# Token ids and distances as a few rows that PE spreads, LayerNorm's last step on DVE, residual products ahead of the first layer

## The chip, the cores and the metric

One Trainium2 chip, eight cores. Every core runs the same program on an eighth of the batch (4 of 32 sequences of 256 tokens) with the same weights; the cores exchange nothing. The metric is the device time in microseconds of the slowest core.

## The reference, cut to what matters

A small language tower: a chunked token mixer, then linear attention with decay, then a mixture of experts. The change touches the first part and one table of the second.

```python
chunks = x.reshape(B, n_chunks, 8)                     # 8 tokens a chunk, 64 words
h = emb[chunks] + pos                                  # word + place in the chunk
local = h + gelu(ln(h) @ lw1 + lb1) @ lw2 + lb2
hmsg = local.mean(axis=2) @ pool_w + pool_b            # first state of a chunk
for _ in range(3):                                     # three rounds over 5 neighbours
    hmsg = ln(hmsg + update(messages(hmsg)))
logits = ln(local + hmsg @ bc_w + bc_b) @ head_w
...
mask = where(t >= e, exp(-slope * (t - e)), 0)         # decay in a block of 128, per head
q_dec = exp(-slope * t)
```

## The kernel before

`local` depends only on the word (64) and its place in the chunk (8), so the kernel makes a table of 512 rows once, and picks from it with 0/1 matrices (`onehot`). The table lies as 128 partitions (64 words, twice) by 4 places. Each core then computes: the table and its mean-pooled part (to the first `hT`, the state of its 128 chunks), three rounds, the rows of all tokens, attention and experts in two halves. Each engine has its program written out by hand in the order it runs; engines wait for each other by semaphores.

The opening, up to the first `hT`, is what is touched:

- SP (L331) issues the loads in one queue: `words` (word vectors and the place vectors, spread over partitions), `small` (identity, biases, slopes, and the distances that the decay tables are made of: `S_DIFF`, `S_NEGC`), the first half of `towerw` (first layer, `pool_w`, `lw2`), the token ids twice, each copied onto 64 partitions, the rest of `towerw`, `consts`.
- DVE (L999) clears `idle`, adds words and places to `htab` (L1039), takes the statistics; POOL raises them to the power -0.5 (`rstd_t`, L1398); DVE copies the transposed table `hcols` out of PSUM (L1052) before and after it writes the normalized `xt` (L1058), then `w2p`, `onehot` (L1069) and constants up to `gh` (L1077).
- PE (L361) runs products on `idle` that nobody reads (`keep_warm`, L366), transposes `htab` by products with the identity (eight instructions, as fp32 takes two), runs four more warm-ups, transposes `xt` (L385), forms `lw2 @ pool_w` (the fold, into `B_FOLD`), the first layer on `lnT`, the residual part of the pooled table (`hcols` by `pool_w`), and the second layer folded with the pooling (`w2p` by `g1`). Then come small products, the pick by `onehot`, and `hT` on ACT.
- ACT (L796) makes the eight decay tables and two others by exp from `small`, loads gelu's table, scales the transposed `xt` to `lnT`, and applies gelu.
- POOL (L1384) writes `pick` over the place of the ids, so it waits for `onehot`.

Time lines name instructions by their line; every product but the transposes is issued by the helper `mm` (L364), every activation by the helper on L799.

## Time and profile before

| | us |
|---|---|
| three runs, median (lowest to highest) | 119.75 (119.72 to 119.88) |
| the profiled execution, its own time | 120.21 |
| its span on the slowest core, 5 | 118.7 |
| spans of the eight cores | 115.7 to 118.7 |
| PE, DVE, ACT, POOL busy on core 5 | 106.6, 67.2, 66.2, 41.2 |

The span runs from a core's first to its last instruction; the execution's time adds what lies around it. In time lines a row is a run of like instructions: start, length, engine, line, what is written and read, their number, and in brackets the idle time ahead and what ended it. The length of a row of matmuls includes the last one's way through the array, so the pace of a run is read from the start of the next row. The clock column of the windows reads 1.00 in the first microseconds of all cores, before any change of the clock was recorded; the pace of the products is what shows the clock there.

### The profile page before, as it was taken

How to read it: one execution, taken by the hardware profiler on the slowest of the kernel's cores; microseconds unless marked ns; L12 is line 12 of the kernel's file. 1: busy time of each engine (PE TensorE's matmuls, PEld its weight loads, DVE VectorE, ACT ScalarE, POOL GpSimd, SP SyncE). 2: the span in 40 equal slices, each digit the busy share in tenths (PEclk: the TensorE clock that was granted, in tenths of full speed). 3: DMA queues.
4: the chain of work that ended last, by engine and by line, in shares of the span. 5: the costliest groups of instructions: out<-in, count | busy, mean ns of one | idle time of the engine just before them, and what ended most of it. 6: DMA issues, size and time to landing. Idle time of an engine off the chain costs nothing.

```text
span 118.7 us, 2806 instructions; the slowest of 8 cores (115.7 to 118.7 us)
## 1 busy us (share of the span) xinstructions
PE 106.6 (90%) x841; PEld 59.7 (50%) x841; DVE 67.2 (57%) x204; ACT 66.2 (56%) x160; POOL 41.2 (35%) x56
## 2 busy tenths in 40 slices
PE   3689997999899898999994999997999999899992
PEld 1177997779687643445552452543344232243371
DVE  1471522053255539899857479961865599365341
ACT  5099647549463593485175577415677756457500
POOL 7351521030110167388504004700480298007500
PEclk9999999999999999999999599999999999999999
DMA  1993019993000000000000000000000000000011
GB/s 28 263 270 139 0 8 240 210 182 101 0 6 0 0 0 0 6 3 3 6 3 0 0 0 6 0 0 0 6 3 0 0 0 0 6 0 3 0 44 44
DMA packets 1774, 4.68 MB, mean 39 GB/s; under 512 B 224, under 2 KB 736, under 8 KB 1632
## 3 DMA queue, kind: packets, MB, share of 16 engines
q1 hardware_dynamic: 1760, 4.51, 15.2%
q8 instruction: 7, 0.11, 0.4%
q14 instruction: 7, 0.06, 0.2%
HBM read 4.24 MB, written 0.26 MB: 38 GB/s over the span
## 4 chain that ended last, share of the span: by engine, by line
PE 67%; DVE 10%; issue 7%; POOL 5%; ACT 4%; DMA 4%; DVEq 0%; SPq 0%; ACTq 0%; POOLq 0%
PE PS L364 63%; DMA sm<-in_small 4%; POOL rstd_f L1398 2%; ACT hT L799 2%; DVE mtok L1261 1%; DVE rw L1258 1%; PE PS L638 1%; ACT square L799 1%; POOL rstd_a L1398 1%; DVE rw L1256 1%; POOL rstd_u L1398 1%; PE PS L526 1%; PE PS L509 1%; DVE rmax L1252 1%; POOL rstd_c L1398 1%
## 5 line engine op out<-in xcount | busy, mean ns | idle before, releaser
L799 ACT ACTIVATE gring<-PS,sm 128x512 f32<-128x512 f32 x36 | 22.9, 682 | 12.8 <-PE PS L364 12.8
L364 PE MATMUL PS<-gring,w_sb 128*64 128x512 f32 x72 | 19.4, 616 | 0.5 <-DVE yacc L1284 0.5
L364 PE MATMUL PS<-idle 128*128 128x128 f16 (+2 forms) x111 | 17.6, 304 | 1.9 <-DVE idle L1036 1.9
L364 PE MATMUL PS<-xs,w_hi 128*128 128x512 f16 x36 | 14.3, 396 | 0.0
L364 PE MATMUL PS<-xs,w_lo 128*128 128x512 f16 x36 | 14.1, 393 | 0.0
L364 PEld LDWEIGHTS PS<-idle 128*128 128x128 f16 x111 | 9.2, 105 | 7.2 <-issue 4.4
L364 PEld LDWEIGHTS PS<-xs,w_hi 128*128 128x128 f16 x36 | 3.5, 98 | 12.2 <-issue 9.9
L1197 DVE TENSOR_TENSOR probs<-PS,decay 128x512 f32<-128x512 f32 x12 | 7.7, 680 | 2.1 <-PE PS L364 2.1
L1444 POOL TENSOR_TENSOR probs<-probs,decay 128x512 f32<-128x512 f32 x4 | 5.1, 1271 | 9.9 <-ACT probs L799 9.8
L1398 POOL TENSOR_TENSOR rstd_c<-ve_c,minus_half 128x2 f32<-128x2 f32 x4 | 2.8, 706 | 12.0 <-DVE ve_c L1028 12.0
L1459 POOL TENSOR_TENSOR yacc<-yacc,ytmp 128x512 f32<-128x512 f32 x3 | 3.8, 1269 | 8.4 <-DVE ytmp L1293 8.4
L1398 POOL TENSOR_TENSOR rstd_u<-ve_u,minus_half 128x1 f32<-128x1 f32 x3 | 1.7, 554 | 14.3 <-ACT square L799 14.3
L364 PEld LDWEIGHTS PS<-gring,w_sb 128*64 128x64 f32 x72 | 3.7, 134 | 4.2 <-issue 3.1
L799 ACT ACTIVATE square<-PS,eps_col 128x128 f32<-128x128 f32 x11 | 3.9, 375 | 2.7 <-PE PS L364 2.5
L799 ACT ACTIVATE qk_hi<-PS 128x512 f16<-128x512 f32 x8 | 4.2, 599 | 2.1 <-PE PS L364 2.0
L364 PE MATMUL PS<-probs,vx 128*32 128x128 f32 x128 | 5.4, 279 | 0.0
L799 ACT ACTIVATE xs<-PS 64x256 f16<-64x256 f32 (+1 forms) x6 | 2.7, 446 | 4.5 <-PE PS L638 2.3
L1110 DVE TENSOR_TENSOR pre<-PS,a_sb 128x128 f32<-128x128 f32 x12 | 2.7, 283 | 4.3 <-ACT a_sb L799 4.3
L799 ACT ACTIVATE o<-PS 64x256 f32<-64x256 f32 x4 | 1.5, 378 | 6.3 <-PE PS L364 6.3
L1272 DVE COPY mb<-PS 128x512 f32<-128x512 f32 x4 | 2.7, 689 | 4.0 <-PE PS L364 4.0
L364 PEld LDWEIGHTS PS<-xs,w_lo 128*128 128x128 f16 x36 | 3.6, 99 | 2.1
L364 PE MATMUL PS<-pre,w2u 128*128 128x128 f32 (+4 forms) x30 | 4.5, 290 | 0.0
(203 smaller groups left out, 231.2 us busy)
## 6 DMA issues: line engine op xcount, KB each, us to landing
w_raw<-in_w SPq DMA_DIRECT2D x2, 576.0 KB, 9.7
tw<-in_towerw SPq DMA_DIRECT2D x1, 608.0 KB, 7.0
w_sb<-in_w SPq DMA_DIRECT2D x1, 576.0 KB, 11.7
wa<-in_attnw SPq DMA_DIRECT2D x1, 388.0 KB, 6.4
words_sb<-in_words SPq DMA_DIRECT2D x1, 320.0 KB, 3.5
tw<-in_towerw SPq DMA_DIRECT2D x1, 320.0 KB, 6.5
cst<-in_consts SPq DMA_DIRECT2D x1, 272.0 KB, 7.1
ids_sb<-in_ids SPq DMA_DIRECT2D x2, 128.0 KB, 5.6
```

What stands on the lines that cost most here:

```text
L364: return nc.tensor.matmul(o, lhsT, rhs, start=start, stop=stop, skip_group_check=True)
L509: nc.tensor.transpose(PS[:, B_TRN, 0:NCHUNK], rtok[:, :], ident).then_inc(s("t_T"), 1)
L526: i = nc.tensor.transpose(PS[0:D, t1_bank(h, c2), c2 * P:(c2 + 1) * P], xn[:, h, c2, :], ident)
L638: i = nc.tensor.transpose(PS[0:D, t2_bank(h, c2), c2 * P:(c2 + 1) * P], xn2[:, h, c2, :], ident)
L799: return nc.scalar.activation(o, i, f, **kw)
L1110: tt(pre[:, d, :], PS[:, B_NBR, N0 - d:N0 - d + NCHUNK], a_sb[:, :], ALU.add).then_inc(s("t_pre"), 1)
L1197: tt(probs[:, b, j, :].rearrange("p (a g c) -> p a g c", a=2, g=2), PS[:, score_bank(h, n), :].rearrange("p (a g c) -> p a g c", a=2, g=2) ...
L1252: ch.step(v.tensor_scalar(rmax[:, h, 3, :], rmax[:, h, 2, :], 1.0, None, ALU.add))
L1272: v.tensor_copy(mb[:, h, pr, :], PS[:, weight_bank(h, pr), :]).then_inc(s(f"m_loaded{h}{pr}"), 1)
L1398: g.tensor_tensor(rstd[key][:, cols], ve[key][:, cols], minus_half[:, cols], ALU.pow).then_inc(s("rstd_" + key), 1)
L1444: g.tensor_tensor(p, p, decay[:, 2 * j:2 * j + 2, :].rearrange("p (o g) c -> p o g c", o=1) .broadcast_to([P, 2, 2, CH]), ALU.mult).then_i ...
L1459: g.tensor_tensor(yacc[:, h, :], yacc[:, h, :], yraw(pr) if h == 0 else ytmp[:, pr % 2, :], ALU.add).then_inc(s("y_sum"), 1)
```

## The change

The ids come once as 8 rows of 128 chunks (`id_rows`), and a new input `rows8` brings 8 rows of 896 numbers (`r8`), both on ACT's queue. DVE casts the ids to fp32. PE spreads them over the 128 partitions by four products with a 0/1 selector (`R_SEL`), and makes the two tables of distances by two products; DVE reads these (with min 0) to `dist` and compares the spread ids in PSUM for `onehot`, in two instructions. `small` shrinks from 503 to 160 columns; `b_proj` and the expert biases move to `consts` (544 to 631 columns). Both `hcols` copies stand ahead of `xt`. DVE writes `lnT` instead of ACT. PE runs 4 warm-ups instead of 7 first, 2 instead of 4 behind the table products, 1 instead of 4 behind the transposes; the fold and the residual products stand ahead of the first layer. `B_FOLD` moves from bank 7 to 2, and the first layer's banks are changed. POOL no longer waits for `onehot`. ACT waits for `consts` at the first expert gelu.

```diff
@@
-S_ID, S_TB, S_COL, S_SLOPE, S_SCOL, S_BPROJ, S_B1, S_B2 = 0, 128, 143, 151, 159, 160, 224, 242
-S_DIFF, S_NEGC, S_END = 247, 375, 503
+S_ID, S_TB, S_COL, S_SLOPE, S_SCOL, S_END = 0, 128, 143, 151, 159, 160
+R_SEL, R_KEY, R_ONE, R_TIME, R_END = 0, 512, 640, 768, 896
...
-        B_SMALL, B_FOLD = 2, 7
+        B_SMALL, B_FOLD, B_DIST = 2, 2, 2
 
         def mlp_bank(f, k):
-            return (5, 2, 0, 4)[2 * k + f]
+            return (5, 0, 4, 2)[2 * k + f]
...
@@ SP
-            for o in range(2):
-                sp.dma_start(ids_sb[64 * o:64 * o + 64, 0:POS // 2, :].rearrange("p c n -> p (c n)"),
-                             ids[o * POS // 2 * NCHUNK:(o + 1) * POS // 2 * NCHUNK].partition_broadcast(64)
-                             ).then_inc(s("ld_ids"), 16)
...
@@ PE
-            keep_warm(6, 7, 512, True)
+            keep_warm(6, 4, 512, True)
+
+            pe.wait_ge(s("ld_rows"), 16)
+            mm(PS[:, B_DIST, 0:CH], r8[:, R_KEY:R_KEY + CH], r8[:, R_TIME:R_TIME + CH])
+            mm(PS[:, B_DIST, CH:2 * CH], r8[:, R_ONE:R_ONE + CH], r8[:, R_TIME:R_TIME + CH]).then_inc(s("dist_mm"), 1)
+            pe.wait_ge(s("id_f32_ready"), 1)
+            for k in range(4):
+                mm(PS[:, local_bank(k // 2), (2 + k % 2) * P:(3 + k % 2) * P], r8[:, R_SEL + k * P:R_SEL + (k + 1) * P],
+                   id_f32[:, :]).then_inc(s("id_mm"), 1)
...
-            keep_warm(6, 4, 512, True)
-
-            for k2 in range(2):
-                for k in (2 * k2, 2 * k2 + 1):
-                    pe.wait_ge(s("xt_ready"), k + 1)
-                    nc.tensor.transpose(PS[:, 4 * k2, k % 2 * P:(k % 2 + 1) * P], xt[:, k, :], ident).then_inc(s("xtT"), 1)
-                keep_warm(6, 2, 256, True)
+            keep_warm(6, 2, 512, True)
...
+            for k2 in range(2):
+                pe.wait_ge(s("hcols_ready"), k2 + 1)
+                for k in (2 * k2, 2 * k2 + 1):
+                    mm(PS[:, pool_bank(k2), k % 2 * P:(k % 2 + 1) * P], hcols[:, k, :], tw[:, T_PW:T_PW + P],
+                       start=k % 2 == 0, stop=False)
+                for k in (2 * k2, 2 * k2 + 1):
+                    pe.wait_ge(s("xt_ready"), k + 1)
+                    nc.tensor.transpose(PS[:, 4 * k2, k % 2 * P:(k % 2 + 1) * P], xt[:, k, :], ident).then_inc(s("xtT"), 1)
+            keep_warm(5, 1, 256, True)
+
             for k in range(2):
                 pe.wait_ge(s("lnT_ready"), k + 1)
                 for f in range(2):
+                    if k == 1 and f == 1:
+                        pe.wait_ge(s("w2p_ready"), 2)
                     mm(PS[:, mlp_bank(f, k), 0:256], tw[:, T_L1 + f * P:T_L1 + (f + 1) * P], lnT[:, k * 256:(k + 1) * 256]
                        ).then_inc(s("mlp1"), 1)
-                if k == 1:
-                    pe.wait_ge(s("w2p_ready"), 2)
-                pe.wait_ge(s("hcols_ready"), k + 1)
-                for c in (2 * k, 2 * k + 1):
-                    mm(PS[:, pool_bank(k), c % 2 * P:(c % 2 + 1) * P], hcols[:, c, :], tw[:, T_PW:T_PW + P],
-                       start=c % 2 == 0, stop=False)
...
@@ ACT
+            act.dma_start(r8[:, :], rows8).then_inc(s("ld_rows"), 16)
+            act.dma_start(id_rows[:, :], ids.rearrange("(c n) -> c n", c=POS)).then_inc(s("ld_ids"), 16)
...
-            for k in range(2):
-                act.wait_ge(s("xtT"), 2 * k + 2)
-                a(lnT[:, k * 256:(k + 1) * 256], PS[:, 4 * k, 0:256], bias=tb[:, B_LB:B_LB + 1],
-                  scale=tb[:, B_LG:B_LG + 1]).then_inc(s("lnT_ready"), 1)
...
@@ DVE
+            dve.wait_ge(s("ld_ids"), 16)
+            v.tensor_copy(id_f32[:, :], id_rows[:, :]).then_inc(s("id_f32_ready"), 1)
+            dve.wait_ge(s("dist_mm"), 1)
+            v.tensor_scalar(dist[:, :], PS[:, B_DIST, 0:2 * CH], 0.0, None, ALU.min).then_inc(s("dist_ready"), 1)
...
-            dve.wait_ge(s("ld_ids"), 32)
-            v.tensor_scalar(onehot[:, :, :], ids_sb[:, 0:POS // 2, :], sm[:, S_COL:S_COL + 1], None, ALU.is_equal
-                            ).then_inc(s("onehot_ready"), 1)
+            dve.wait_ge(s("id_mm"), 4)
+            for k in range(2):
+                v.tensor_scalar(onehot[:, 2 * k:2 * k + 2, :],
+                                PS[:, local_bank(k), 2 * P:4 * P].rearrange("p (c n) -> p c n", c=2), sm[:, S_COL:S_COL + 1],
+                                None, ALU.is_equal).then_inc(s("onehot_ready"), 1)
```

The beginning of PE's order before, from the warm-ups to the first product of the second layer (`r` below is `r8`, `id_f` is `id_f32`, `sm,htab` the table products, `tw,hcols` the residual products, `tw` alone and `sm,tw` the fold; one row may be several instructions):

```order
L364 MATMUL PS<-idle 128x512 x6
L364 MATMUL PS<-sm,htab 128x128 [waits ld_small,htab_ready]
L364 MATMUL PS<-sm,htab 128x128 x3
L364 MATMUL PS<-idle 128x512 x4
L385 MATMUL PS<-sm,xt 128x128 [waits xt_ready] x2
L364 MATMUL PS<-idle 128x256 x2
L385 MATMUL PS<-sm,xt 128x128 [waits xt_ready] x2
L364 MATMUL PS<-idle 128x256 x2
L364 MATMUL PS<-tw 128x128 [waits ld_mlp]
L364 MATMUL PS<-tw 128x128
L364 MATMUL PS<-sm,tw 128x1
```

The same place now:

```order
L364 MATMUL PS<-r 128x128 [waits ld_rows]
L364 MATMUL PS<-r 128x128
L364 MATMUL PS<-id_f,r 128x128 [waits id_f32_ready]
L364 MATMUL PS<-id_f,r 128x128 x3
L364 MATMUL PS<-sm,htab 128x128 [waits ld_small,htab_ready]
L364 MATMUL PS<-sm,htab 128x128 x3
L364 MATMUL PS<-idle 128x512 x2
L364 MATMUL PS<-tw 128x128 [waits ld_mlp]
L364 MATMUL PS<-tw 128x128
L364 MATMUL PS<-sm,tw 128x1
L364 MATMUL PS<-tw,hcols 128x128 [waits hcols_ready]
L364 MATMUL PS<-tw,hcols 128x128
```

Six products stand ahead of the table products, the first behind a wait for the rows; the fold has moved ahead of the transposes of `xt`, which follow the residual products. The first layer before:

```order
L364 MATMUL PS<-lnT,tw 128x256 [waits lnT_ready]
L364 MATMUL PS<-lnT,tw 128x256
L364 MATMUL PS<-tw,hcols 128x128 [waits hcols_ready]
L364 MATMUL PS<-tw,hcols 128x128
L364 MATMUL PS<-lnT,tw 128x256 [waits lnT_ready]
L364 MATMUL PS<-lnT,tw 128x256
L364 MATMUL PS<-tw,hcols 128x128 [waits w2p_ready,hcols_ready]
```

and now:

```order
L364 MATMUL PS<-idle 128x256
L364 MATMUL PS<-lnT,tw 128x256 [waits lnT_ready]
L364 MATMUL PS<-lnT,tw 128x256
L364 MATMUL PS<-lnT,tw 128x256 [waits lnT_ready]
L364 MATMUL PS<-lnT,tw 128x256 [waits w2p_ready]
L364 MATMUL PS<-w2p,g 128x128 [waits g1_ready]
```

No residual products stand between its four products any more. The beginning of DVE's order now (before, `htab` came right behind `idle`, one `hcols` copy stood behind `xt`, and `w2p` followed it):

```order
L1048 CAST id_f<-id_rows 8x128 [waits ld_ids]
L1050 TENSOR_SCALAR dist<-PS 128x256 [waits dist_mm]
L1053 TENSOR_TENSOR htab<-words_sb 128x256 [waits ld_words]
L1053 TENSOR_TENSOR htab<-words_sb 128x256
```

and behind the statistics:

```order
L1066 COPY hcols<-PS 128x256 [waits hcol_mm] x2
L1073 TENSOR_SCALAR xt<-htab,mv_t,rstd_t 128x128 [waits rstd_t] x4
L1078 TENSOR_SCALAR lnT<-PS,sm 128x256 [waits xtT] x2
L1081 COPY w2p<-PS 128x256 [waits w2p_mm]
L1083 TENSOR_TENSOR pbias<-PS,sm 128x1 [waits ld_small]
```

The table is made behind two new waits, for the ids and for the distance products; the `lnT` instructions stand between `xt` and `w2p`.

## Rows read from the trace of the kernel before

**Rows 1.** Cores: span and mean granted TensorE clock of three cores

```profile
core 0: 117.7 us, clock 0.986
...
core 3: 115.7 us, clock 1.000
...
core 5: 118.7 us, clock 0.986
```

**Rows 2.** Chain that ended last, core 5: start, length, what

```profile
1.06 0.37 SPq L333
1.48 4.59 DMA sm<-in_small
...
18.04 0.39 ACT hT L799
```

**Rows 3.** Timeline of PE, core 5: start us, us, engine, line, what

```profile
1.87 3.15 PE L364 MATMUL PS<-idle 128*128 128x512 f16 x7 [1.87 <-DVE idle L1036]
6.31 2.05 PE L364 MATMUL PS<-sm,htab 128*128 128x128 f32 x8 [1.29 <-DMA sm<-in_small]
8.15 1.91 PE L364 MATMUL PS<-idle 128*128 128x512 f16 x4
...
11.17 0.61 PE L364 MATMUL PS<-tw 128*128 128x128 f32 x4
...
11.76 1.11 PE L364 MATMUL PS<-lnT,tw 128*128 128x256 f32 x4
12.71 0.61 PE L364 MATMUL PS<-tw,hcols 128*128 128x128 f32 x4
13.15 1.03 PE L364 MATMUL PS<-lnT,tw 128*128 128x256 f32 x4
...
14.46 1.95 PE L364 MATMUL PS<-w2p,g 128*128 128x128 f32 x16
```

**Rows 4.** Timeline of DVE, core 5

```profile
4.62 0.76 DVE L1039 TENSOR_TENSOR htab<-words_sb 128x256 f32<-128x256 f32 x2 [2.90 <-DMA words_sb<-in_words]
...
7.61 0.42 DVE L1052 COPY hcols<-PS 128x256 f32<-128x256 f32 x1 [0.82 <-PE PS L364]
7.95 1.11 DVE L1058 TENSOR_SCALAR xt<-htab,mv_t,rstd_t 128x128 f32<-128x128 f32 x4
...
13.39 0.33 DVE L1077 TENSOR_SCALAR gh<-tw,sm 128x64 f32<-128x64 f32 x1
```

**Rows 5.** Timeline of ACT, core 5

```profile
10.59 1.19 ACT L799 ACTIVATE lnT<-PS,sm 128x256 f32<-128x256 f32 x2
```

**Rows 6.** Timelines of PE, core 0

```profile
5.58 2.05 PE L364 MATMUL PS<-sm,htab 128*128 128x128 f32 x8 [0.56 <-DVE htab L1039]
7.42 1.91 PE L364 MATMUL PS<-idle 128*128 128x512 f16 x4
```

**Rows 7.** Timeline of DVE, core 0

```profile
4.67 0.76 DVE L1039 TENSOR_TENSOR htab<-words_sb 128x256 f32<-128x256 f32 x2 [2.95 <-DMA words_sb<-in_words]
...
7.61 1.35 DVE L1058 TENSOR_SCALAR xt<-htab,mv_t,rstd_t 128x128 f32<-128x128 f32 x4 [0.31 <-POOL rstd_t L1398]
```

**Rows 8.** Timeline of ACT, core 0

```profile
17.01 0.38 ACT L799 ACTIVATE hT<-PS,pbias 128x128 f32<-128x128 f32 x1
```

**Rows 9.** Timeline of PE, core 3

```profile
5.41 2.05 PE L364 MATMUL PS<-sm,htab 128*128 128x128 f32 x8 [0.39 <-DVE htab L1039]
7.25 1.08 PE L364 MATMUL PS<-idle 128*128 128x512 f16 x4
```

**Rows 10.** Timeline of ACT, core 3

```profile
16.20 0.38 ACT L799 ACTIVATE hT<-PS,pbias 128x128 f32<-128x128 f32 x1
```

**Rows 11.** DMA issues, core 5: KB each, us from issue to landing

```profile
words_sb<-in_words SPq DMA_DIRECT2D x1, 320.0 KB, 3.5
tw<-in_towerw SPq DMA_DIRECT2D x1, 320.0 KB, 6.5
...
out<-xn SPq DMA_DIRECT2D x2, 64.0 KB, 1.6
```

More of the change, by code:

```diff
@@ L99, in settle, with build @@
         self.eng.wait_ge(self.sem, self.k if count is None else count)
-def build(nc, ids, words, small, consts, towerw, attnw, w1, w2, out):
+def build(nc, ids, rows8, words, small, consts, towerw, attnw, w1, w2, out):
     with ExitStack() as ctx:
@@ L804, in _ @@
             act.wait_ge(s("ld_small"), 16)
+            act.wait_ge(s("dist_ready"), 1)
             for hd in range(H):
[L807 removed]
+                i = a(decay[:, 2 * (hd % 4) + hd // 4, :], dist[:, 0:CH], ACT.Exp, scale=slope_bc[:, hd:hd + 1])
             i.then_inc(s("decay_raw"), 1)
@@ L1059, in _ @@
                                 ALU.subtract, ALU.mult).then_inc(s("xt_ready"), 1)
-            hcols_copy(1)
+            for k in range(2):
+                dve.wait_ge(s("xtT"), 2 * k + 2)
+                v.tensor_scalar(lnT[:, k * 256:(k + 1) * 256], PS[:, 4 * k, 0:256], tb[:, B_LG:B_LG + 1], tb[:, B_LB:B_LB + 1],
+                                ALU.mult, ALU.add).then_inc(s("lnT_ready"), 1)
             dve.wait_ge(s("w2p_mm"), 1)
@@ L1495, in _ @@
                 sum_unit(1, pr)
-_INS = ["ids", "words", "small", "consts", "towerw", "attnw", "w1", "w2"]
+_INS = ["ids", "rows8", "words", "small", "consts", "towerw", "attnw", "w1", "w2"]
 def shape_constants():
-    c = np.zeros((P, C_END), np.float32)
+    c = np.zeros((P, C_SHAPE), np.float32)
     c[:, C_CEN:C_CEN + P] = np.eye(P) - 1.0 / DT
@@ L1518, in shape_constants, with spread_rows @@
     return c
-def distances():
-    e, t = position(np.arange(CH))[:, None], position(np.arange(CH))[None, :]
-    return np.concatenate([-np.maximum(t - e, 0), np.broadcast_to(-t, (CH, CH))], axis=1).astype(np.float32)
+def spread_rows():
+    r = np.zeros((POS, R_END), np.float32)
+    r[:, R_SEL:R_SEL + 4 * P] = np.repeat(np.eye(POS).reshape(POS, 2, 4, 1), VOCAB, axis=3).transpose(0, 2, 1, 3).reshape(POS, -1)
+    r[0, R_KEY:R_KEY + CH] = position(np.arange(CH))
+    r[1, R_KEY:R_KEY + CH] = 1.0
+    r[1, R_ONE:R_ONE + CH] = 1.0
+    r[0, R_TIME:R_TIME + CH] = 1.0
+    r[1, R_TIME:R_TIME + CH] = -position(np.arange(CH))
+    return r
 def constant_columns():
@@ L1585, in laid_out @@
     arrays = {
-        "words": words, "consts": shape_constants(),
-        "small": np.concatenate([np.eye(P, dtype=np.float32), tb, constant_columns(), every(w["slopes"]), slope_col,
-                                 every(w["b_proj"]), np.stack(b1t, axis=1), b2, distances()], axis=1),
+        "words": words, "rows8": spread_rows(),
+        "consts": np.concatenate([shape_constants(), every(w["b_proj"]), np.stack(b1t, axis=1), b2], axis=1),
+        "small": np.concatenate([np.eye(P, dtype=np.float32), tb, constant_columns(), every(w["slopes"]), slope_col],
+                                axis=1),
         "towerw": np.concatenate([t["lw1"], t["pool_w"], t["lw2"].T, tiles(t["lw2"], 2), tiles(t["msg_w1"], 2),
```

24 lines of the change are left out of this document (15 added, 9 removed).

## The prediction

> **What bounds the kernel now.** I read the cores first. Core 5 is the slowest at 118.7 us, core 0 has 117.7 and core 3 has 115.7 [rows 1]. The metric is the slowest core, so the question is what makes core 5 late. The chain of waits of core 5 answers for its beginning: the issue of the first transfer, then 4.59 us until `small` has landed, then almost only TensorE up to the first hT, which ACT starts at 18.04 [rows 2]. The first hT starts at 17.01 on core 0 and at 16.20 on core 3 [rows 8, 10]. From there on every core does the same: 118.7 - 18.04 = 100.7 us, 117.7 - 17.01 = 100.7, and 115.7 - 16.20 = 99.5. So core 5 loses its time against core 3 in two places: 1.8 us ahead of hT, and 1.2 us later, where cores of mean clock 0.986 were slower than the one with 1.000 [rows 1]. The change touches only what stands ahead of hT; later work keeps its order.
>
> The timeline of PE shows why the cores differ there. The seven 512-column warm-up products of core 5 begin at 1.87 and take 3.15 us together, about 0.43 each, which is the 1.2 GHz level (at 2.4 GHz 512 columns last half that). The eight table products begin at 6.31, after an idle pause of 1.29 us, and the next instruction starts 1.84 later: 0.23 each. Four more warm-up products then still take 0.43 each. From 12.71 to 13.15 four products of the same 128-column form take 0.11 each: 2.4 GHz [rows 3]. On core 3, with a pause of 0.39, the four warm-up products behind the table products take 1.08 in all, so its clock rose at about 7.3. Core 0 paused 0.56, and there they take 1.91: its clock was still low at 9 [rows 6, 9]. The lateness is a late transfer and, through it, a late clock.
>
> **The change, part by part, on core 5's time line.** (1) *Rows.* Two small transfers go out on ACT's queue, which idled, and the ids' two leave SP's. What they take to land is not in this trace. The shortest transfer there is 1.6 us from issue to landing (64 KB stores); the longest reasonable is with the words, 3.5 us after an issue at 1.06 [rows 2, 11]. That is 2.7 to 4.6. I take 3.6: eight rows of 3.6 KB are nearer in size to the small store, but travel beside the words. The two issues stand ahead of ACT's table load; its next need is `small`, later.
>
> (2) *The four distance and eight id products.* Four warm-ups end at 1.87 + 4 x 0.43 = 3.6. The distance products are 4 instructions, the id products 8 (fp32 goes in two passes, as in the x8 of the table products). At 0.23 each [rows 3] they run 3.6 to 4.5 and 4.5 to 6.4. They stand where PE now pauses, so they replace 1.29 us of idling and three warm-ups. The cast of the ids on DVE is done before 4.5.
>
> (3) *DVE.* It reads the distances from PSUM before the table is made, 0.42 as the copy of `hcols` of the same width [rows 4]: 4.7 to 5.1. So the table starts at 5.1 instead of 4.62, 0.5 later; what waits for it is the normalization. On core 0, where only that counted, xt began 2.94 and ended 4.29 us behind the table's start [rows 7]: xt from 8.0 to 9.4 now. Both `hcols` copies go ahead of xt. If the second comes at 7.95, it ends at 8.35 and xt at 9.5.
>
> (4) *SP.* `small` has 80 KB instead of 251.5 and the ids' 256 KB are gone. The table products can't start before 6.4 anyway, so its landing (6.07 now) [rows 2] leaves the path; it can't cost anything unless later than 6.4. The first half of `towerw`, 6.5 us behind its issue now [rows 11], about 8.4, has 171 KB less ahead; I take 7.5. With no gain it would hold the fold 0.2.
>
> (5) *PE from the table products on.* They start at 6.4. I take core 3's clock, high from 7.3, since the pause is as short or shorter: 4 instructions at 0.23, 4 at 0.11, end 7.8. Two warm-ups at 0.22: 8.2. The fold, 0.59 as now (11.17 to 11.76): 8.8. Two pairs of residual products at 0.44 each and two pairs of transposes at about 0.22 each, and one 256-column warm-up: 10.2. The second pair of transposes needs xt at 9.5 and begins at 9.9.
>
> (6) *lnT on DVE.* ACT needed 1.19 for the two, behind its table load, from 10.59 [rows 5]. DVE does each in 0.42 right behind xt: 9.5 to 9.9, and the second at 10.4 to 10.8. The first layer so starts at 10.2. ACT's own work moves with `small` and is done before the first gelu's input, at about 10.7; at its present time it is just there.
>
> (7) *First layer.* Its two pairs of products start at 11.76 and 13.15, each with residual products behind it (12.71 to 13.15 is 0.44); all of it, to 14.46, is 2.70 [rows 3], so a pair of the first layer takes 0.87 to 0.95. Without the residual products it is 2 x 0.87 = 1.74: 10.2 + 1.74 = 11.9. The last product waits for `w2p` (10.8 + 0.42 + a little = 11.3), which comes before its turn at 11.5. From there to hT nothing changes: 18.04 - 14.46 = 3.58. hT at 15.5, 2.5 earlier on core 5, 1.5 on core 0, 0.7 on core 3.
>
> (8) *Work at no cost.* The compare of the ids becomes two reads of PSUM, 0.84 at most, behind w2p; `gh`, last of that row on DVE, starts at 13.4 now [rows 4] and then at about 12.7, needed by PE near 14.3. If that cover went, 0.4 would be lost. The gelu biases move to `consts`, needed 50 us later.
>
> **Sum.** The other bound of the clock on PE: a rise at 5.6 lets the words' chain decide and gives a first layer at 9.7, hT 15.0. A rise at 8.5 makes hcols end at 8.2, the first layer start at 11.0, hT 16.3. One core of eight will be near the late end, so I take 16.0 for the slowest: 2.0 less than 18.04. The profiled execution took 120.21; 120.21 - 2.0 = 118.2. The median of the runs shown, 119.75, stands 0.46 below it, as if their slowest core were less late, and part of this the new kernel can't gain again; I take off 0.1: **118.1 us**.
>
> A rule speaks against step 1. The Trainium skill (DMA: Bandwidth & Descriptors, "Issuing engines are not separate DMA queues") says that transfers issued by several engines run interleaved on the same 16 DMA engines and that a second issuing engine saves only issue time. By it the rows are not free of the words, and could land as late as they do. The trace has no issue on ACT's queue to test it; it bears on the first rival.
>
> **Rivals.** *A: the rows land with the words, at 4.6.* For it: both move at the same time. Against: 28 KB and 4 KB beside 320 KB. Then PE pauses 1.0 from 3.6, nearly core 5's 1.29 [rows 3], and DVE's wait for the distances holds the table until 6.0, 1.4 later than now: xt ends at 10.3, the first layer starts at 10.8 at best. If the clock also rises only at 10.6 as on core 5, the table products run 7.4 to 9.2, warm-ups to 10.1, fold and the rest to 12.4: hT = 12.4 + 1.74 + 3.58 = 17.7. Time 118.3 to 119.9, likeliest 119.6: no change. Chance 0.10.
>
> *B: slower, by the clock.* The twelve new products use 8 of 128 rows of the array, and three 512-column warm-ups are gone. If such products don't hold up the clock, PE stays at 1.2 GHz through everything up to the first layer: 32 instructions x 0.23 (4 + 8 + 8 + 4 + 8) = 7.4, warm-ups 1.1, transposes and the one-column products 1.1, so from 3.6 to 13.2, hT 18.5, time 120.7, or 120.2 beside the median. It decides where the first layer starts later than 12.7 (11.76 plus the 0.96 saved behind it). For it: core 0 kept 1.2 GHz after a pause of 0.56 only. Against: PE is issued work without a pause longer than 0.3. Chance 0.10.
>
> *C: the 1.2 us behind hT go too*, if no slow core meets the low clock there: 117.0. Against: two of the three cores of [rows 1] had it, and nothing there is changed. Chance 0.06. *D: the slowest core isn't late in the median runs*, so that only the 0.96 of step 7 and little else is gained: 118.8; it lies in the forecast's own spread.
>
> **Numbers.** Forecast 0.74, A 0.10, B 0.10, C 0.06. About 0.2% (0.24 us) is what a measurement of this kernel can tell from no change. Faster: 0.74 + 0.06 + 0.04 of A = 0.84; within: 0.05; slower: 0.10 and 0.01 of A. The forecast's own range runs from 117.4 (hT 15.3 on the slowest, rows near 3.0) to 118.9; C pulls the low end to 117.2 and A the high end to 119.3.
>
> **What would show it.** In the changed profile: ACT's queue lands the rows by 3.8; the table starts at about 5.1; the eight table products start at 6.4 without a pause over 0.3; 0.11 per product by 8.5 on all cores; the first layer starts at 10 to 11 with 1.74 behind it; hT at 15.0 to 16.3 on all cores; 99.5 or 100.7 behind it. Rows later than 4.3, or 0.23 per product past 9 us on a core, would make it wrong.

## The result, and the profile after

The changed kernel takes 122.91 us (median of four runs, 122.57 to 123.22) beside 119.73 for the kernel before on the same chip: ratio 1.0261, 95% interval 1.0208 to 1.0315. It is 3.2 us slower; 118.1 was forecast. All times and ratios leave out slow runs, in which a die's granted clock is lower or the time is over 1.5% above the kernel's fastest; ratios are to the kernel before, run beside it on the same chip. The profiled execution took 123.22. Its slowest core is 7, with a span of 121.7 against 118.7 before [rows 1].

Cores, span and mean granted clock:

```profile
core 0: 120.1 us, clock 0.998
...
core 5: 119.9 us, clock 0.983
...
core 7: 121.7 us, clock 0.984
```

ACT, core 7, the first hT:

```profile
19.28 0.38 ACT L808 ACTIVATE hT<-PS,pbias 128x128 f32<-128x128 f32 x1
```

That splits the loss of the slowest core. hT starts at 19.28 instead of 18.04 [rows 2]: 1.24 ahead of it, where a gain of 2.0 was forecast. And 121.7 - 19.28 = 102.4 behind it, where the comparable cores before had 100.7: 1.7 more. Both show on all cores. hT starts at 17.43 to 19.28 (before 16.20 to 18.04), and behind it stand 101.1 to 101.2 us on cores 0, 2 and 3 and 102.3 to 102.5 on the others, 1.7 above 99.5 and 100.7. The two values in each kernel differ by what is called *the dip* below: by the trace's clock records the granted clock of some cores falls to 0.5 once between 63 and 70 us, and those cores take 1.2 us longer.

The chain that ended last, core 7, start, length, what:

```profile
1.64 3.65 DMA id_rows<-in_ids
...
5.39 0.23 DVE id_f L1048
...
5.75 4.06 PE PS L364 x16
...
10.77 2.53 DVE xt L1073 x3
...
13.89 4.83 PE PS L364 x34
```

PE, core 7 (the columns of [rows 3]):

```profile
4.40 1.19 PE L364 MATMUL PS<-r 8*128 8x128 f32 x4 [0.67 <-DMA r<-in_rows]
...
5.75 2.04 PE L364 MATMUL PS<-id_f,r 8*128 8x128 f32 x8 [0.15 <-DVE id_f L1048]
...
7.72 2.08 PE L364 MATMUL PS<-sm,htab 128*128 128x128 f32 x8
...
9.59 1.06 PE L364 MATMUL PS<-idle 128*128 128x512 f16 x2
```

The table products, which answer to the second line of [rows 3], are due at 7.72 instead of 6.31 and all eight run at 0.23: (9.59 - 7.72) / 8. The two warm-ups behind them still take 0.43 each. By the trace's clock records TensorE rises to 2.4 GHz at 10.1 to 12.8 us on the eight cores; in the kernel before it did so at 5.0 to 10.8, on six of them by 7.4. In this document "the rise" is always the first such record of a core. It comes from one profiled execution of each kernel, on eight cores.

DVE and POOL, core 7:

```profile
9.05 0.42 DVE L1066 COPY hcols<-PS 128x256 f32<-128x256 f32 x1 [0.85 <-PE PS L364]
9.91 0.42 DVE L1066 COPY hcols<-PS 128x256 f32<-128x256 f32 x1 [0.43 <-PE PS L364]
10.25 3.05 DVE L1073 TENSOR_SCALAR xt<-htab,mv_t,rstd_t 128x128 f32<-128x128 f32 x4
```

```profile
11.33 1.89 POOL L1436 CAST ids_sb<-cst 128x2048 f16<-128x2048 f32 x1
```

xt starts 2.3 later than on core 5 before [rows 4], held by two copies that wait for PE. Then it takes 3.05 instead of 1.11, and the excess lies under a copy of POOL, the one into `pick` (the row names `ids_sb`, whose place `pick` takes). Cores 0 and 2 show the same (2.73 and 2.76), the other five 1.10 to 1.32.

Behind hT, the second half's normalization, DVE and then POOL, core 7:

```profile
85.97 0.23 DVE L1032 BATCH_NORM_AGGREGATE mv_c<-st_c 128x2 f32<-128x6 f32 x2
86.53 0.25 DVE L1032 BATCH_NORM_AGGREGATE mv_c<-st_c 128x2 f32<-128x6 f32 x2 [0.33 <-DVE mv_c L1032]
86.70 0.36 DVE L1038 TENSOR_SCALAR ve_c<-mv_c 128x2 f32<-128x2 f32 x2
87.12 0.75 DVE L1307 TENSOR_SCALAR g<-PS,cst 128x512 f32<-128x512 f32 x1
87.79 3.12 DVE L1172 TENSOR_SCALAR xn<-h_res,mv_c,rstd_c 128x64 f32<-128x64 f32 x4
```

```profile
88.31 2.55 POOL L1469 TENSOR_TENSOR g<-g,mb 128x512 f32<-128x512 f32 x2
```

DVE stands still for 0.33 between two groups of the same small instruction, and xn takes 3.12. On core 5 before, POOL's two multiplications stood apart, at 86.12 and 87.76 of 1.27 and 1.26, and xn took 1.93. So three things were to be explained: the late clock, xt, and the loss behind hT. The experiments take the last two first.

### The profile page after: what moved, and what is told of

It is laid out like the page before. It is cut to its first block, busy times and chain, and to the rows that moved or that the text cites. A ratio compares the mean times of both kernels' runs of the same rounds, so it can differ in the third digit from the quotient of the medians.

```text
span 121.7 us, 2822 instructions; the slowest of 8 cores (119.8 to 121.7 us)
## 1 busy us (share of the span) xinstructions
PE 108.2 (89%) x845; PEld 61.9 (51%) x845; DVE 72.0 (59%) x209; ACT 65.1 (53%) x158; POOL 41.0 (34%) x56
## 4 chain that ended last, share of the span: by engine, by line
PE 60%; DVE 14%; issue 9%; POOL 5%; ACT 5%; DMA 3%; ACTq 1%; DVEq 1%; POOLq 0%
PE PS L364 57%; DMA id_rows<-in_ids 3%; DVE xn L1172 3%; DVE xt L1073 2%; POOL rstd_f L1418 2%; ACT hT L808 1%; DVE mtok L1281 1%; POOL rstd_c L1418 1%; DVE rw L1278 1%; ACT square L808 1%; POOL rstd_a L1418 1%; DVE rw L1276 1%; POOL rstd_u L1418 1%; PE PS L535 1%; PE PS L518 1%
## 5 line engine op out<-in xcount | busy, mean ns | idle before, releaser
L808 ACT ACTIVATE gring<-PS,cst 128x512 f32<-128x512 f32 x36 | 22.9, 683 | 12.9 <-PE PS L364 12.8
L364 PE MATMUL PS<-idle 128*128 128x128 f16 (+2 forms) x103 | 15.0, 289 | 1.9 <-DVE idle L1046 1.9
L364 PEld LDWEIGHTS PS<-idle 128*128 128x128 f16 x103 | 8.3, 104 | 6.0 <-issue 3.3
L1463 POOL TENSOR_TENSOR probs<-probs,decay 128x512 f32<-128x512 f32 x4 | 5.1, 1272 | 10.3 <-ACT probs L808 10.3
L1444 POOL TENSOR_TENSOR hcount<-hT,cst 128x128 f32<-128x128 f32 x3 | 1.4, 455 | 9.8 <-ACT hT L808 9.8
## 6 DMA issues: line engine op xcount, KB each, us to landing
w_sb<-in_w SPq DMA_DIRECT2D x1, 576.0 KB, 11.6
```

The costliest lines, as they stand in the source:

```text
L364: return nc.tensor.matmul(o, lhsT, rhs, start=start, stop=stop, skip_group_check=True)
L808: return nc.scalar.activation(o, i, f, **kw)
L1444: g.tensor_tensor(hcount[:, :].rearrange("p (b n) -> p b n", b=NB), hT[:, :].rearrange("p (b n) -> p b n", b=NB), cnt, ALU.mult).then_inc( ...
L1463: g.tensor_tensor(p, p, decay[:, 2 * j:2 * j + 2, :].rearrange("p (o g) c -> p o g c", o=1) .broadcast_to([P, 2, 2, CH]), ALU.mult).then_i ...
```

## Experiments

All edits keep the whole computation. What was measured comes from the timed runs and from the profile of each kernel.

### POOL's dropped wait

```diff
             pool.wait_ge(s("ld_cst"), 16)
+            pool.wait_ge(s("onehot_ready"), 2)
             g.memset(mT[:, :, :], 0.0).then_inc(s("pick_ready"), 1)
```

> One wait is put back: POOL's clearing of mT and its copy into `pick` again wait for both halves of `onehot`. Theory P (port contention): in the changed kernel the copy into `pick` ran on POOL during DVE's four xt instructions on cores 0, 2 and 7, and those took 2.73, 2.76 and 3.05 us together against 1.10 to 1.32 on the other cores. So here xt takes 1.1 to 1.4 us on all eight cores, hT of cores 0, 2 and 7 starts 1.2 to 1.8 us earlier than 18.93, 18.61 and 19.28, and the time falls by 0.5 to 1.3 us from 122.9 (the slowest core is then one of those that were not hit). Rival (xt is long because PE or the chain of the normalization is late): xt keeps 2.7 to 3.0 us on some core and the time stays within 0.3 of 122.9. What follows hT is the same in both: 101.2 or 102.4 us. Since `pick` is needed only tens of us later, nothing should get slower by the wait.

xt took 1.10 to 1.37 on all eight cores: the copy of POOL is the cause. The Trainium skill (SBUF — State Buffer, "SBUF: two separate sides") calls the port pair that DVE and GpSimd share an exclusive lock that the first holds for its whole instruction; the rows agree: on core 7 of the changed kernel the four took 3.05 under POOL's copy of 1.89. But the time was 122.76 (ratio 1.0258, 1.0211 to 1.0306): no gain by itself. In this profile the slowest hT, 19.80 on core 5, came from a rise at 13.8. So a core that POOL never hit can be as late as those that it did, by its clock alone. My forecast of 0.5 to 1.3 us had left that out.

### The place of DVE's pauses

```diff
             v.memset(idle[:, :], 0.0).then_inc(s("idle_ready"), 1)
+            for k in range(9):
+                v.memset(scratch[:, k:k + 1], 0.0)
```

> The kernel before with nine one-column memsets of a scratch tile on DVE behind the one of `idle`, where DVE waits for the words anyway; no part of the change is in it. The changed kernel has nine more records on DVE than the one before. Theory C (the place of DVE's pauses): DVE stands still for about 0.41 us at a fixed instruction number, every 128 records, and the nine new instructions moved these pauses from places where DVE waits anyway into its path. Then this kernel shows behind hT what the changed one showed: 101.0 to 101.3 without and 102.2 to 102.5 with the dip of the clock, where the kernel before has 99.5 and 100.7; xn of the second half 2.8 to 3.2 us instead of 1.9; time 121.0 to 121.6, slower by 1.1 to 1.6%. Rival (the 1.7 us behind hT come from data or order that the change moved, such as PSUM banks or the later hT itself): nothing changes behind hT, 119.5 to 120.0.

> The changed kernel with twelve one-column memsets of a scratch tile on DVE, so that its pause that stood ahead of the second half's statistics falls twelve instructions earlier, into a wait. Theory C: behind hT 99.8 to 100.6 us without the dip of the clock and 101.0 to 101.6 with it, instead of 101.2 and 102.4; time lower by 0.8 to 1.6 us than 122.9. Rival (not the place of the pauses): behind hT still 101.2 and 102.4, time 122.6 to 123.3. hT itself starts as in the changed kernel in both, or 0.1 to 0.4 later where a pause falls on the chain ahead of it.

The first is the kernel before with nine instructions more, the second the changed one with twelve. The nine cost 121.39 us (two runs; ratio 1.0148, 1.0089 to 1.0207), and behind hT stood 101.1, or 102.0 to 102.3 with the dip: the loss of the changed kernel, without the change. DVE, core 7, and POOL:

```profile
85.64 3.12 DVE L1155 TENSOR_SCALAR xn<-h_res,mv_c,rstd_c 128x64 f32<-128x64 f32 x4
```

```profile
86.16 2.55 POOL L1453 TENSOR_TENSOR g<-g,mb 128x512 f32<-128x512 f32 x2
```

The twelve in the changed kernel brought it to 121.60 (ratio 1.0160, 1.010 to 1.022) and behind hT to 99.6 to 99.7, or 100.8 to 100.9. DVE, core 7, and POOL, with its two multiplications apart again:

```profile
85.91 1.94 DVE L1175 TENSOR_SCALAR xn<-h_res,mv_c,rstd_c 128x64 f32<-128x64 f32 x4
```

```profile
86.07 1.27 POOL L1472 TENSOR_TENSOR g<-g,mb 128x512 f32<-128x512 f32 x1
87.71 1.27 POOL L1472 TENSOR_TENSOR g<-g,mb 128x512 f32<-128x512 f32 x1 [0.37 <-ACT mb L809]
```

The trace shows why a count matters. On all cores of all four kernels the 316th record of DVE starts 0.39 to 0.44 us behind the start of the one ahead of it, whatever the two are. In the kernel before the place is at xn, in the changed one and the one with nine more at the second pair of `mv_c`, whose group ahead takes 0.1 a piece. In the one with twelve more it is among small casts at 80.6, and the next record, `h_res`, waits 2.3 for PE in all of them. There is a second such place 127 or 128 records earlier. The change has nine records more on DVE (401 against 392), so the standstill fell on the statistics; POOL's `rstd_c` was 0.35 late (85.14 instead of 84.79 on core 5, where `h_res` starts at 83.09 in both kernels), its two multiplications ran back to back, and xn, which runs beside them, paid 1.2. What the pause is was not tried. The Trainium skill (Runtime: NRT & Kernel Launch, "Instruction fetch mechanics") has engines stream their instructions in blocks of 256 whose crossing is mostly hidden. The places here are 127 or 128 records apart, half of that, and their 0.4 is hidden only where DVE waits anyway, so that no run here shows them to be the same thing.

### Both repairs together

> The changed kernel with POOL's wait for `onehot` put back and the twelve memsets on DVE, its 8-row products left as they are. It is the partner of the one with all three repairs: the difference between the two is the rows alone. Theory: xt 1.1 to 1.4 us on every core, behind hT 99.7 or 100.9, hT of the slowest core still 18.5 to 19.8 by the late clock, time 120.6 to 121.6, still slower than before by 0.7 to 1.6%, and 1 to 2.3 us slower than the one with all three. Rival (the late clock costs little once the other two are gone): within 0.5 us of the one with all three.

120.76 us, ratio 1.0072 (1.0028 to 1.0116). hT at 17.71 to 18.90, rise at 10.1 to 13.1. These two took 2.1 of the 3.2 us. What is left is ahead of hT; the further variants of the changed kernel carry both, but for the first of three below.

### The rise of the clock: rows or pauses

First, in the kernel before, the seven warm-ups alone:

```diff
-            keep_warm(6, 7, 512, True)
+            for _ in range(7):
+                mm(PS[:, 6, 0:512], idle[0:8, 0:P], idle[0:8, 0:512])
```

> The kernel before, only its seven first warm-up products of 512 columns take 8 rows of `idle` instead of 128: same count, same columns, nothing else is touched, and their results are not used. Theory B: they leave the clock low as if PE stood still; on all cores it rises only at 9.5 to 13 us where the kernel before has 5.0 to 10.75, so the table products and the transposes run at 0.23 on all cores, hT at 17.0 to 18.6 on every core, behind hT 99.5 or 100.7 as before; time 119.8 to 121, slower by 0.2 to 1.0. Rival (the number of rows does not matter to the clock): rise and hT spread as before, 16.2 to 18.0, with cores that rise at 5 to 7; time 119.4 to 120.0.

> The kernel before, only its seven first warm-up products (512 columns, fp16, 0.43 us each) are seven products of 128 fp32 columns on all 128 rows, each of two records of about 0.23 us: the form of the spreading products with full rows, 3.2 us in all as before. Theory K (the form matters: a short product with its own weight load keeps PE's row in the profile busy but counts less for the clock): no core rises at 5 to 8, all at 8.5 to 12, as with 8 rows; hT 16.7 to 18.3; time 119.5 to 120.3. Rival (rows alone matter): the rises spread as in the kernel before, over half of the cores at 4.7 to 7.4, hT from 16.2.

With 8 rows the rise came at 9.0 to 11.3 on all eight cores. With 128 rows and 128 fp32 columns it came at 5.0 to 7.2 on six and at 10.0 and 10.4 on two, as in the kernel before: the form does not matter, the rows do. Two cores whose warm-ups take the same time and run into the table products without a pause, first 8 rows and core 5 (rise at 9.33), then 128 rows and core 1 (rise at 6.16):

```profile
1.86 3.14 PE L364 MATMUL PS<-idle 8*128 8x512 f16 x7 [1.86 <-DVE idle L1037]
4.95 2.05 PE L364 MATMUL PS<-sm,htab 128*128 128x128 f32 x8
6.80 1.91 PE L364 MATMUL PS<-idle 128*128 128x512 f16 x4
```

```profile
1.87 3.32 PE L364 MATMUL PS<-idle 128*128 128x128 f32 x14 [1.87 <-DVE idle L1037]
5.02 1.67 PE L364 MATMUL PS<-sm,htab 128*128 128x128 f32 x8
6.53 1.03 PE L364 MATMUL PS<-idle 128*128 128x512 f16 x4
```

The times hardly moved, 119.98 (1.0001, 0.9965 to 1.0038) and 119.57 (0.9973, 0.9923 to 1.0022): the kernel before has a late core in most runs anyway, and the metric is that one.

Then the pauses, again in the kernel before: nine warm-ups instead of seven, `keep_warm(6, 9, 512, True)`.

> The kernel before with nine instead of seven 512-column warm-up products ahead of the table products; nothing else. They end at 5.7 to 5.9 us instead of 5.0 where the clock is low and cover the pause of 0.39 to 1.29 us. Theory H (pauses ahead of the table products delay the rise): every core rises at 4.5 to 7.5 where the kernel before has 5.0 to 10.75, hT at 16.2 to 17.0 on every core, behind it 99.5 or 100.7, time 118.5 to 119.2, faster by 0.4 to 0.9%. Rival (the time of the rise is not decided by this pause): rises still spread to 9 or 10.8, slowest hT 17.6 to 18.2, time within 0.3 of the kernel before.

Rise at 4.6 to 7.6 on all cores, time 119.04, ratio 0.9954 (0.9925 to 0.9984): what stands between the seven warm-ups and the table products is the other cause. The two products more add work and shorten the pause (to 0.41 at most, from 1.29) in one edit, and no run tells the two apart. hT is at 16.05 to 17.49; the latest three cores now wait 0.8 to 1.1 us for lnT on ACT.

Last, both in the change. With seven warm-ups instead of four; with r8 and `id_f32` on 128 rows, zero below the eight; with both:

```diff
-            act.dma_start(r8[:, :], rows8).then_inc(s("ld_rows"), 16)
+            act.dma_start(r8[0:32, :], rows8).then_inc(s("ld_rows"), 16)
...
+            v.memset(r8[32:64, :], 0.0).then_inc(s("ld_rows"), 1)
+            v.memset(r8[64:128, :], 0.0).then_inc(s("ld_rows"), 1)
```

> The changed kernel with POOL's wait and twelve memsets on DVE, and seven instead of four 512-column warm-up products ahead of the distance products; they end at 5.0 where the clock is low, 0.6 to 1.3 us behind the landing of the rows. Theory H (the long warm-ups bring the rise): rise at 4.7 to 8 on most cores, the id and table products there at 0.11 to 0.2, hT at 16.5 to 18; time 119.5 to 120.6 against 120.8 with four. Rival (the delay of the distances, and with them of DVE's table, costs as much as the clock gives): DVE's table starts at 6.1 to 6.8, xt at 9.2 or later, hT 17.7 to 19, time 120.8 to 121.8.

> The kernel with POOL's wait and memsets on DVE (8-row products, rise at 10.1 to 13.1 us, 120.8 us), with the twelve spreading products on 128 rows; DVE clears the lower rows of r8 while it waits for the ids (two of its twelve memsets are replaced by these), so POOL's clearing of vx stays at 1.2 to 3.4 us and cannot hold the cast, which should take 0.2 us again at 5.0 to 5.4 (1.24 in the two kernels whose edit moved that clearing). Theory B (8-row products do not hold up the clock): rise at 5 to 9 us on at least half of the cores, table products under 0.2 each there, hT at 16.2 to 17.9, time 118.8 to 120.4. Rival (pauses of 0.4 to 0.7 us ahead of the distance and the id products are enough to hold it back): rise at 9.5 to 13, hT 17.7 to 18.9, time 120.5 to 121.2.

> The changed kernel with all repairs: POOL's wait, ten memsets and two clearings of r8 on DVE, the spreading products on 128 rows, and seven 512-column warm-up products ahead of them. Theory (rows and pauses together decide the rise): every core rises at 4.5 to 8 us and none falls before hT, xt at 8.9 to 9.5, hT at 16.2 to 17.2 on every core, behind it 99.7 or 100.9; time 118.6 to 119.6, level with the kernel before, and 1.3 to 2.2 us less than with 8 rows (120.9). What is left against the kernel before with nine warm-ups is the later table on DVE. Rival (the rows have no part in it): some cores still rise at 10 to 13, hT 18.3 to 19.7, time 120.5 to 121.2.

| warm-ups, rows of the twelve products | rise, us | hT, us | time, us | ratio |
|---|---|---|---|---|
| 4, 8 (both repairs) | 10.1 to 13.1 | 17.7 to 18.9 | 120.76 | 1.0072 |
| 7, 8 | 4.7 to 5.6 on four, 10.7 to 13.9 on four | 16.4 to 19.7 | 120.87 | 1.0082 |
| 4, 128 | 8.8 to 11.1 | 17.2 to 18.6 | 120.83 | 1.010 (two runs, no interval) |
| 7, 128 | 4.5 to 7.4 | 16.0 to 17.1 | 119.40 | 1.0000 |

One alone gives nothing on the slowest core, both together give 1.4 us, or 0.7% (0.9 us) by the ratios, as the kernels ran on different chips. The middle rows each missed part of what was expected of them, as each repair alone still leaves late cores. In the third row PE still paused 0.5 to 1.9 us ahead of the distance products, since r8, now of 32 rows, landed at 4.1 to 5.5; in the fourth the warm-ups cover that. The clearest piece is core 0 with seven warm-ups and 8 rows. PE has no idle time from 1.87 on, and the clock rises at 13.92:

```profile
1.87 3.14 PE L365 MATMUL PS<-idle 128*128 128x512 f16 x7 [1.87 <-DVE idle L1047]
4.95 1.22 PE L365 MATMUL PS<-r 8*128 8x128 f32 x4
5.96 1.91 PE L365 MATMUL PS<-id_f,r 8*128 8x128 f32 x8
7.80 2.08 PE L365 MATMUL PS<-sm,htab 128*128 128x128 f32 x8
9.67 1.06 PE L365 MATMUL PS<-idle 128*128 128x512 f16 x2
```

Core 2 of that kernel had risen at 4.68 and fell back from 8.09 to 11.50, behind the 8-row products. With 128 rows in the same kernel no core did. Core 2 there:

```profile
5.15 0.98 PE L365 MATMUL PS<-r 128*128 128x128 f32 x4
5.96 1.06 PE L365 MATMUL PS<-id_f,r 128*128 128x128 f32 x8
7.47 1.13 PE L365 MATMUL PS<-sm,htab 128*128 128x128 f32 x8 [0.46 <-DVE htab L1058]
```

The Trainium skill (TensorE: Matmul & The Clock Gate, "What's actually happening") says that the clock follows how busy PE has been and not a number of matmuls. The runs agree that the count is nothing (fourteen short products in place of seven long ones left the rises as they were), and show that a busy row in the profile is not enough: 8-row products fill it like others. The changed kernel itself shows the same without any edit. Core 3, whose rise at 12.76 is the latest of the eight, has no pause over 0.15 from 1.86 on:

```profile
1.86 1.86 PE L364 MATMUL PS<-idle 128*128 128x512 f16 x4 [1.86 <-DVE idle L1046]
3.66 1.22 PE L364 MATMUL PS<-r 8*128 8x128 f32 x4
4.95 2.04 PE L364 MATMUL PS<-id_f,r 8*128 8x128 f32 x8
6.93 2.08 PE L364 MATMUL PS<-sm,htab 128*128 128x128 f32 x8
```

Cores 1 and 5 have none either and rose at 11.15 and 10.10. So pauses are not needed for the late rise there; four warm-ups followed by 3 us of 8-row products are enough.

The last kernel is level with the kernel before (1.0000, 0.9966 to 1.0035). So with the clock repaired the change gains nothing. Its table starts at 5.7 to 6.8 and xt at 8.7 to 9.8, where the kernel before has 4.3 to 4.7 and 7.2 to 8.0.

### Three kernels with 128 rows that misled

> The changed kernel with r8 and the ids on 128 rows, of which only eight carry values (32 rows of r8 by the transfer, all others cleared by POOL ahead of it), so that the twelve spreading products have the same columns and results but use all 128 rows of the array. Theory B (products with 8 rows do not hold up the clock): in the changed kernel and in its two variants run so far the granted clock rose at 10.1 to 13.8 us, on no core before the 8-row products were over. Here it rises at 5 to 8.5, the later table products take 0.11 instead of 0.23 us each, and the first hT of the slowest core starts at 17.0 to 18.2 instead of 19.28, time 121.0 to 122.2. Rival (the clock rose late because the rows landed late and PE paused, or because three warm-up products are gone): the rise stays at 10 to 13.8 on nearly all cores and the time within 0.5 of 122.9. The transfer of the ids waits for POOL's clearing here, which can cost up to 0.5 us in both.

> The three repairs together: the spreading products on 128 rows, POOL's wait for `onehot` put back, and twelve one-column memsets on DVE that move its pauses. Theory (B, P and C are separate and add up): hT of the slowest core at 16.5 to 17.8, xt 1.1 to 1.4 us on every core, behind hT 99.7 without and 100.9 us with the dip of the clock, time 118.3 to 119.8: between 1.2% faster than the kernel before and level with it. Rival (the rows land too late for the new order to win anything even at the high clock): hT at 18 or later on some core and the time 120 to 121, no better than before.

> The partner of the kernel with POOL's wait and twelve memsets on DVE (8-row products): the same, with the twelve spreading products on 128 rows, and this time the ids' transfer waits for nothing (POOL clears the tile behind the cast instead of the one ahead of it), as it did in the first kernel with 128 rows, where PE then paused up to 1.1 us ahead of the id products. Only r8's transfer is larger (32 rows instead of 8). Theory B (8-row products leave the clock low): the rise comes at 5.5 to 9.5 us on at least half of the cores, where the partner has 10.1 to 13.1; the table products of those cores take 0.11 to 0.2 each; hT at 16.3 to 17.9; time 118.8 to 120.4 against the partner's 120.8. Rival (the pauses ahead of the distance and id products alone hold the rise back): rise at 10 to 13, hT 17.7 to 18.9, time 120.4 to 121.2.

Here POOL cleared the lower rows, ahead of its clearing of vx. The first gives no time that can be compared; its rises were 8.8 to 11.6. The others took 121.30 (1.0115, 1.0029 to 1.0200) and 121.51 (1.0162, 1.0126 to 1.0199), slower than their partner with 8 rows (120.76, 1.0072), the first of them within the intervals, and the rise stayed at 9.6 to 12.8. I first read that as the rival. POOL and DVE, third kernel, core 3, show an own cost of the edit:

```profile
3.45 2.24 POOL L1422 MEMSET vx<- 128x2560 f32 x1
...
5.87 0.53 POOL L1424 MEMSET qdec<- 128x512 f32 x1
```

```profile
5.23 1.24 DVE L1052 CAST id_f<-id_rows 8x128 f32<-8x128 int32 x1 [3.36 <-DMA id_rows<-in_ids]
```

POOL's clearings run to 6.40, and the cast of the ids, 0.21 elsewhere, takes 1.24. It starts anywhere from 4.9 to 5.5 on the eight cores and ends at 6.48 or 6.49 on each: POOL holds it, as it held xt. PE paused up to 1.25 for it, and 0.45 to 1.49 ahead of the distance products. That is why the rows were cleared by DVE in the kernels of the section above.

### The place of the ids, and the distances

The id products were moved behind the residual products of their bank, PE's pauses filled (five and two warm-ups); then the distances went back into `small` as well:

> The repaired kernel (POOL's wait back, twelve memsets on DVE, 8-row products as in the change) with the eight id products moved behind the table products, two of each pair behind the residual products of their bank, and PE's pauses filled with 128-row warm-up products: five ahead of the distance products, two between them and the table products. Theory E (the place of the id products): in the changed kernel they stand for 2 us between the distances and the table products and make hcols' copies, and with them xt behind them on DVE, about 2 us later than in the kernel before (9.2 to 10.3 instead of 7.2 to 8.0). Here the table products start at 6.0 to 6.8, xt at 8.2 to 9.2, the clock rises at 7 to 10, hT starts at 15.8 to 17.3 on every core, behind it 99.7 or 100.9, time 118.0 to 119.6. Rival (xt is held by the table, which waits for the distances, not by the id products): xt stays at 9.2 to 10.3, hT 17.7 to 18.9, time 120.4 to 121.0 as without the move.

> The new order, the ids by eight rows with their products behind the table products, POOL's wait and thirteen memsets on DVE; but the distances come with `small` again (208 KB instead of 80), without their products and without DVE's read of PSUM ahead of the table, and PE has its seven first warm-up products again. Theory F (the distances by rows cost, the ids by rows do not, if they stand late): the table starts at 4.6 to 5.1 instead of 5.3 to 6.0, xt at 7.4 to 8.2, hT at 15.3 to 17.3, time 118.2 to 119.4, level with or below the one with the distances by rows and the ids behind the table. Rival (the ids' transfer, not the distances, holds DVE ahead of the table): the table starts at 5.0 to 5.6 on most cores and the time is 119.4 or more.

Both are slower than their partner with both repairs (120.76, 1.0072): 122.21 (1.0236, 1.0213 to 1.0259) and 121.26 (1.0156, 1.0121 to 1.0191). xt did start earlier, at 9.15 to 9.57 and 7.57 to 8.89, but hT at 18.4 to 20.0 and 17.1 to 19.0. PE, second kernel, core 3:

```profile
11.16 0.71 PE L364 MATMUL PS<-id_f,r 8*128 8x128 f32 x4
11.80 0.44 PE L399 MATMUL PS<-sm,xt 128*128 128x128 f32 x2
12.07 0.61 PE L364 MATMUL PS<-tw,hcols 128*128 128x128 f32 x4
```

Behind the table there is no free time on PE: 0.64 per four id products stand ahead of each pair of transposes. The distances by rows cost about 1 us more than by `small` (122.21 against 121.26, though the warm-ups ahead differ too); but on six of eight cores the table didn't start at 4.6 to 5.1 there, it waited for the ids' cast until 5.2 to 5.5. The rival held in that.

### The new order alone

Loads, ids and distances as before, two warm-ups behind the table, nineteen memsets on DVE; then five; then nine ahead and three behind:

> The kernel before with only the new order: both hcols copies ahead of xt and lnT's two steps on DVE, fold and residual products ahead of the first layer, two warm-up products of 512 columns behind the table products instead of four, and nineteen one-column memsets on DVE while it waits for the words, so that its later instructions keep a number at which its pauses cost nothing. Loads, distances and ids are those of before, no 8-row product is in it. Theory: the order itself is worth what the prediction said of it, about 1 us (first layer 1.74 instead of 2.70): hT at 15.3 to 17.2, slowest core 17.2, behind it 99.5 to 100.9; time 118.6 to 119.4, faster by 0.3 to 1.0%. Rival (the residual products only filled pauses of PE, or the clock, with fewer products behind the table, rises later and takes it back): hT 16.2 to 18.2 as before, time within 0.3 of the kernel before.

> The kernel before with the new order alone and the nineteen memsets, and now five instead of two 512-column warm-up products behind the table products. With two, PE stood 0.67 to 1.73 us until the first half of towerw had landed (fold at 7.86 to 9.00), and on core 1 the clock fell at 9.93 after it had risen at 6.52, so that its hT started at 18.18 where seven cores had 15.81 to 17.66. Theory G: the five products take 1.1 us at 2.4 GHz and cover most of that pause, so no core falls back ahead of hT; hT at 15.6 to 17.7 on all cores; time 118.3 to 119.3, faster than before by 0.1 to 0.9%. Rival: on cores whose clock rises late they take 0.43 each, 2.1 us, and the fold comes later than with two: slowest hT 17.8 to 18.6, time 119.2 to 119.8, no change.

> The kernel before with the new order alone and nineteen memsets on DVE, with nine warm-up products ahead of the table products and three behind. Theory H: all cores rise at 4.5 to 7.5, and the order then gives on all of them what it gave on the cores that rose early (hT at 15.7 to 16.2 instead of 16.2 to 16.6); time 118.0 to 118.8, faster by 0.7 to 1.3%. Rival (towerw's landing at 7.9 to 9.0, or a late rise on some core, decides the slowest one): hT of some core at 17.5 to 18.2 and the time 119.0 to 119.8.

119.34 (0.9986, 0.9954 to 1.0018), 120.41 (1.0063, 1.0043 to 1.0084) and 118.87 (0.9939, 0.9912 to 0.9966). The last is the fastest kernel of the study, 0.6% under the kernel before: rises at 4.5 to 6.5, hT at 15.7 to 16.8. With five warm-ups behind, a core of late clock spends 0.43 on each, as the rival said. The order itself gives about 0.4 where the clock is early (hT 15.8 to 16.2 on five cores, against 16.2 to 16.6 on six), not 0.96; a sixth core, 5, with its rise at 7.10, waited 1.24 for towerw and had 17.01. Core 1 of the first of the three, whose profiled execution took 120.51, shows what a pause alone can do: the clock had risen at 6.52, PE waited 1.73 for towerw until 9.00, and the clock fell at 9.93. Cores 5 and 7 waited 1.2 without a fall. PE, two warm-ups behind, core 3:

```profile
7.86 0.68 PE L365 MATMUL PS<-tw 128*128 128x128 f32 x4 [0.67 <-DMA tw<-in_towerw]
...
10.65 1.97 PE L365 MATMUL PS<-lnT,tw 128*128 128x256 f32 x8 [0.45 <-DVE lnT L1064]
```

The first layer is 1.80 long instead of 2.70 but starts at 10.65 instead of 9.92 on the same core before, as the products moved ahead of it now stand there, behind towerw.

## Why the prediction was wrong, by its steps

- **Step 5, the clock, failed.** "I take core 3's clock, high from 7.3, since the pause is as short or shorter": the products of step 2 are the reason that it isn't. Rival B had the mechanism and the paces: 0.23 for everything up to the table's end, hT forecast at 18.5, measured 17.4 to 19.3. It got 0.10, because "PE is issued work without a pause longer than 0.3" was held against it. That premise is what failed, and not only the length of the pause (0.67 on core 7): cores 1, 3 and 5 had no pause over 0.15 and rose at 10.1 to 12.8. The runs show in its place that 8-row products do not hold up the clock, and that four warm-ups ahead of them are too few: with 128 rows and seven warm-ups all cores rise by 7.4. Which share the three missing warm-ups have as work, and which as a cover of pauses, stays open.
- **"From there on" and "Work at no cost" failed.** The prediction took 100.7 behind hT as it was, and its one case that moved it, C, made it shorter. Yet 1.7 us of loss came from there, more than the 1.24 ahead of hT on the slowest core. Nine more instructions on DVE were counted nowhere, and neither was what is hidden in a pause and what is not. So the time lies above every case, B's 120.7 included.
- **Step 8, POOL's wait.** The diff drops `pool.wait_ge(s("onehot_ready"), 1)`, and I didn't price it. It had kept a copy of 1.89 off the port that xt needs. Worth 0.8 us once DVE's count is mended (121.60 to 120.76; 1.1 by the ratios, 1.0160 and 1.0072, whose intervals overlap).
- **Steps 1 and 2.** The distance products started at 3.66 to 4.40, taken 3.6, within the bounds; the ids' cast stood at 4.37 to 5.39 on the cores, not "before 4.5", as their 4 KB took up to 3.65 us to land beside words of 3.0 to 3.9. The products took about 0.25 each, close to the 0.23 taken.
- **Steps 3 and 6.** The table started at 5.33 to 6.05 instead of 5.1, and xt at 9.2 to 10.3 instead of 8.35: the `hcols` copies, put ahead of it, waited for table products that came 0.3 to 1.3 later than 6.4 and stayed at 0.23. lnT on DVE took 0.53 to 0.55 each instead of 0.42, and PE had no wait for it over 0.15.
- **Step 7 was right in its durations.** First layer 13.89 to 15.70, 1.81 against 1.74; from there to hT 3.58, as forecast. But of the 0.96 saved, the new order alone kept 0.4.
- **Step 4 was right.** PE never waited for `small` or towerw, on any core. But it was right with some luck: PE came to the fold only at 9.4 or later, and the first half of towerw landed at 5.8 to 8.8, not surely at 7.5. In the new order alone, where PE comes there earlier, it waits 0.39 to 1.73 for it on six of eight cores.

## What to carry to other kernels

Ask of every product that is to fill a pause how many rows of the array it uses, not only how long it is: one with 8 rows holds the place on PE, and here it left the clock at 1.2 GHz for what followed. Before a change adds or removes instructions on an engine, find where that engine stands still at a fixed record number, and what the new count moves there; a few memsets in an idle stretch settle whether a loss far from the edit is only that. And where a wait is dropped, price what starts earlier against what runs on the shared port then.

## What was not expected of the hardware

- DVE pauses of 0.39 to 0.44 us at the 316th record, and again 127 or 128 records ahead of it; nine one-column memsets made the kernel before 1.5% slower.
- A POOL instruction stretches DVE's in the same time: xt 1.1 to 3.05, xn 1.93 to 3.12, a cast of 8 rows 0.21 to 1.24.
- PE without idle time from 1.87 us on, with the rise at 13.92 (12.76 in the changed kernel), where about 3 us of that were 8-row products; with 128-row products in their place the latest rise of eight cores was 7.4.
- Two transfers of 28 and 4 KB, alone on ACT's queue, landed 2.6 to 3.7 us behind their issue, where DVE or PE waited for them, beside the 320 KB of words.
